# Reordering the front stage of an eight-core minGRU and expert kernel: input planes first on TensorE, two loads on ScalarE's queue, front planes split on VectorE

### What does this kernel compute?

```python
x_in = silu(einsum('bsd,de->bse', h, W1) + b1)       # h = layernorm(x) * (1 + ca) + sa, x is (4, 1024, 128)
x_skip = silu(einsum('bsd,de->bse', h, W2) + b2)     # 512 channels
z = sigmoid(einsum('bse,ef->bsf', x_in, Wz) + bz)
h_tilde = einsum('bse,ef->bsf', x_in, Wh) + bh
# scan over the sequence: h[t] = (1 - z[t]) * h[t-1] + z[t] * h_tilde[t]
x = x + ga * (einsum('bse,ed->bsd', x_skip + hscan, Wo) + bo)
h = layernorm(x) * (1 + cb) + sb
x_attn = layernorm(h) * ln_g + ln_b; x_attn = x_attn @ attn_w + attn_b + h
# 8 experts by position: gelu(x_attn @ w1[e] + b1[e]) @ w2[e] + b2[e]
x = x + gb * gelu(y @ next_w + next_b)
# sa, ca, ga, sb, cb, gb = six slices of silu(c) @ wmod; |ga| and |gb| are at least 0.25
```

### Which lines change?

TensorE: the zero products ahead of the front stage are 3 and 4 where they were 2; the input planes of the front half (high and low) come ahead of the modulation rows; the mean of the attention weights is taken ahead of the fourth block of the gate, not the third. Loads: the second x load and the first of wmod are issued from ScalarE's queue. VectorE: the front planes' high and low parts are both made on VectorE, each plane's beside the gate weight block of the same number; the attention weights are scaled ahead of the last gate block and their mean is subtracted right after the hidden weights' low parts. ScalarE: the own half's high parts are made here, and the hidden weights' high parts move to GpSimd.

```diff
@@ SyncE
             load_x(0)
-            load_x(1)
             sp.dma_start(cols[:], cols_d).then_inc(s_cols_in, 16)
-            sp.dma_start(wmod[:, 0:2 * D], wmod_d[:, 0:2 * D]).then_inc(s_wmod1_in, 16)
@@ GpSimd
-            xin_low(0, range(J))
+            split_hi("wh", range(J))
...
-            xin_low(1, range(J))
+            own_low()
@@ ScalarE
+            def own_high():
+                for j in range(J):
+                    act.wait_ge(s_xin, J + j + 1)
+                    nc.scalar.activation(xin_hi[:, j, N:], xin_plane(1, j), ACT.Copy).then_inc(s_xin_hi1, 1)
...
+            nc.scalar.dma_start(x_all[:, x_tiles(1)], x_in[:, x_tiles(1)]).then_inc(s_x_in[1], 16)
+            nc.scalar.dma_start(wmod[:, 0:2 * D], wmod_d[:, 0:2 * D]).then_inc(s_wmod1_in, 16)
...
+            input_planes(0, range(2))
             modulated(1)
-            input_planes(0)
+            input_planes(0, range(2, 4))
             input_planes(1)
             skip_planes()
+            own_high()
             load_table(ACT.Sigmoid)
-            split_hi("wh")
@@ VectorE
-            def xin_high(half, j):
-                dve.wait_ge(s_xin, J * half + j + 1)
-                nc.vector.tensor_copy(xin_hi[:, j, half * N:(half + 1) * N], xin_plane(half, j)).then_inc(s_xin_hi, 1)
+            def front_split(j):
+                dve.wait_ge(s_xin, j + 1)
+                nc.vector.tensor_copy(xin_hi[:, j, 0:N], xin[:, j]).then_inc(s_xin_hi, 1)
+                dve.wait_ge(s_xin_hi, j + 1)
+                nc.vector.tensor_tensor(xin_lo[:, j, 0:N], xin[:, j], xin_hi[:, j, 0:N], ALU.subtract).then_inc(s_xin_lo, 1)
...
             normalised1(2)
+            modulated_low(0)
             normalised1(3)
-            modulated_low(0)
+            dve.wait_ge(s_rows_psum, 1)
+            nc.vector.tensor_copy(mod_rows[:], bank[5][:, 0:3 * D + 1]).then_inc(s_rows, 1)
             dve.wait_ge(s_lb_psum, 1)
             nc.vector.tensor_copy(ab_part[:], bank[6][:, P:2 * P]).then_inc(s_ab, 1)
-            dve.wait_ge(s_rows_psum, 1)
-            nc.vector.tensor_copy(mod_rows[:], bank[5][:, 0:3 * D + 1]).then_inc(s_rows, 1)
+            front_split(0)
             split_lo("w2")
+            modulated_low(1)
             split_lo("wz", blocks=range(1))
-            modulated_low(1)
-            xin_high(0, 0)
-            xin_high(0, 1)
+            front_split(1)
             split_lo("wz", blocks=range(1, 2))
-            xin_high(0, 2)
-            xin_high(0, 3)
-            split_lo("wz", blocks=range(2, J))
-            for j in range(J):
-                xin_high(1, j)
+            front_split(2)
+            split_lo("wz", blocks=range(2, 3))
+            front_split(3)
+            nc.vector.tensor_scalar(raw["wa"][:], raw["wa"][:], cols[:, C_G:C_G + 1], None, ALU.mult).then_inc(s_wa_ready, 1)
+            split_lo("wz", blocks=range(3, J))
+            split_lo("wh")
+            dve.wait_ge(s_wa_mean, 1)
+            nc.vector.tensor_tensor(raw["wa"][:, 0], raw["wa"][:, 0], bank[0][:, 0:D], ALU.subtract).then_inc(s_wa_ready, 1)
...
-            nc.vector.tensor_scalar(raw["wa"][:], raw["wa"][:], cols[:, C_G:C_G + 1], None, ALU.mult).then_inc(s_wa_ready, 1)
             gate_rows()
-            split_lo("wh")
             gate_residual1()
             attention_bias()
-            dve.wait_ge(s_wa_mean, 1)
-            nc.vector.tensor_tensor(raw["wa"][:, 0], raw["wa"][:, 0], bank[0][:, 0:D], ALU.subtract).then_inc(s_wa_ready, 1)
@@ TensorE
-                    if i == 2:
+                    if i == 3:
                         mean_of_attention()
...
             modulation()
-            keep_busy(bank[0], 2)
+            keep_busy(bank[0], 3)
             pe.wait_ge(s_ident, 1)
             transpose_n1(0)
+            keep_busy(bank[0], 4)
+            input_planes_high(0)
+            input_planes_low(0)
             modulation_rows()
-            input_planes_high(0)
             shift_through_attention()
             transpose_n1(1)
-            input_planes_low(0)
             input_planes_high(1)
             input_planes_low(1)
             skip_planes()
```

More of the change, by code:

```diff
@@ L191, in build_program @@
         s_xin_psum, s_xin, s_xin_hi, s_xin_lo = sem("s_xin_psum"), sem("s_xin"), sem("s_xin_hi"), sem("s_xin_lo")
+        s_xin_hi1, s_xin_lo1 = sem("s_xin_hi1"), sem("s_xin_lo1")
         s_skip_psum, s_skip = sem("s_skip_psum"), sem("s_skip")
@@ L224, in expert, with x_tiles @@
             return PARTS[p].start // SLOT_TILES
+        x_in = x_d.rearrange("p (t d) -> p t d", d=D)
+        def x_tiles(k):
+            return slice(X_LOADS[k].start, X_LOADS[k].stop)
         def tile_cols(i):
@@ L270, in load_weight @@
                     sp.dma_start(raw[n][:, at], w_d[n].rearrange("p (b c) -> p b c", b=b)[:, at]).then_inc(loaded, 16)
-            x_in = x_d.rearrange("p (t d) -> p t d", d=D)
             def load_x(k):
-                tiles = slice(X_LOADS[k].start, X_LOADS[k].stop)
-                sp.dma_start(x_all[:, tiles], x_in[:, tiles]).then_inc(s_x_in[k], 16)
+                sp.dma_start(x_all[:, x_tiles(k)], x_in[:, x_tiles(k)]).then_inc(s_x_in[k], 16)
             load_x(0)
-            load_x(1)
             sp.dma_start(cols[:], cols_d).then_inc(s_cols_in, 16)
-            sp.dma_start(wmod[:, 0:2 * D], wmod_d[:, 0:2 * D]).then_inc(s_wmod1_in, 16)
             load_weight("w1")
@@ L312, in rsqrt, with own_low @@
                                         ).then_inc(s_rstd[n], 1)
[L314 to L319, removed]
+            def own_low():
+                for j in range(J):
+                    pool.wait_ge(s_xin_hi1, j + 1)
+                    nc.gpsimd.tensor_tensor(xin_lo[:, j, N:], xin_plane(1, j), xin_hi[:, j, N:], ALU.subtract
+                                            ).then_inc(s_xin_lo1, 1)
             def mixed_low(p, j):
@@ L398, in split_hi @@
             def split_hi(n):
-                for i in range(J) if n == "wh" else (slice(0, WEIGHTS[n][0]),):
-                    act.wait_ge(s_raw[n][i // 2 if n == "wh" else 0], 16)
-                    nc.scalar.activation(w_hi[n][:, i], raw[n][:, i], ACT.Copy, scale=WSCALE).then_inc(s_w_hi[n], 1)
+                act.wait_ge(s_raw[n][0], 16)
+                nc.scalar.activation(w_hi[n][:], raw[n][:], ACT.Copy, scale=WSCALE).then_inc(s_w_hi[n], 1)
             def modulated(half):
@@ L992, in gate_plane @@
                     if j == 0:
-                        pe.wait_ge(s_xin_lo, 2 * J)
+                        pe.wait_ge(s_xin_lo1, J)
                 elif grp == 2:
```

### What does the profiler show before the change?

How to read it: one execution, slowest core, us unless ns; L and a number is a source line. 1 busy time by engine, 2 the same in 40 slices (tenths; PEclk the granted TensorE clock), 3 DMA queues, 4 the chain that set the end, 5 groups by cost and what they waited for, 6 DMA issues and landing times.

```text
span 91.0 us, 2141 instructions; the slowest of 8 cores (88.7 to 91.0 us)
## 1 busy us (share of the span) xinstructions
PE 77.3 (85%) x607; PEld 50.7 (56%) x607; DVE 70.0 (77%) x188; ACT 45.5 (50%) x107; POOL 33.3 (37%) x53
## 2 busy tenths in 40 slices
PE   1956699899993099999999999999999957899960
PEld 0313346444440043444445888899999934688830
DVE  2454966899999999984787802997999999779951
ACT  4204420799999500598000373148247841568940
POOL 4035277158989800000000000053416655755500
PEclk9999555999999975999999999999999999579999
DMA  0689999895000000000000000000000000000011
GB/s 10 133 201 242 229 322 346 230 311 209 25 0 4 0 7 0 0 0 0 0 0 0 0 7 0 0 4 4 7 0 7 0 0 0 4 0 7 4 58 58
DMA packets 3467, 5.52 MB, mean 61 GB/s; under 512 B 512, under 2 KB 1792, under 8 KB 3456
## 3 DMA queue, kind: packets, MB, share of 16 engines
q1 hardware_dynamic: 3312, 5.33, 21.0%
q10 hardware_dynamic: 144, 0.07, 0.2%
HBM read 5.13 MB, written 0.26 MB: 59 GB/s over the span
## 4 chain that ended last, share of the span: by engine, by line
PE 56%; DVE 17%; issue 11%; DMA 7%; ACT 3%; SPq 3%; DVEq 0%; ACTq 0%
PE bank L915 11%; PE bank L911 11%; PE bank L912 11%; DMA wmod_sb<-wmod 7%; DVE xin_hi L594 4%; PE bank L939 3%; PE bank L943 3%; PE bank L1096 2%; DVE wz_lo L544 2%; PE bank L1146 2%; DVE hs L622 2%; PE bank L1078 2%; DVE bb L604 2%; PE bank L1086 1%; PE bank L1101 1%
## 5 line engine op out<-in xcount | busy, mean ns | idle before, releaser
L324 POOL TENSOR_TENSOR s_lo<-wh_raw,s_hi 128x128 f16<-128x128 f32 (+1 forms) x10 | 6.1, 606 | 33.4 <-ACT s_hi L443 33.4
L915 PE MATMUL bank<-xin_lo,wz_hi 128*128 128x128 f16 (+2 forms) x64 | 16.6, 284 | 0.0
L911 PE MATMUL bank<-xin_hi,wz_hi 128*128 128x128 f16 (+2 forms) x64 | 16.6, 284 | 0.0
L912 PE MATMUL bank<-xin_hi,wz_lo 128*128 128x128 f16 (+2 forms) x64 | 16.4, 281 | 0.0
L911 PE MATMUL bank<-xin_hi,wh_hi 128*128 128x128 f16 (+2 forms) x64 | 15.9, 272 | 0.0
L915 PE MATMUL bank<-xin_lo,wh_hi 128*128 128x128 f16 (+2 forms) x64 | 15.9, 272 | 0.0
L912 PE MATMUL bank<-xin_hi,wh_lo 128*128 128x128 f16 (+2 forms) x64 | 15.9, 272 | 0.0
L430 ACT ACTIVATE z<-bank,cols_sb 128x128 f32<-128x128 f32 (+2 forms) x16 | 7.6, 473 | 10.9 <-PE bank L915 10.9
L604 DVE SCALAR_TENSOR_TENSOR bb<-bank,bh,z 128x128 f32<-128x128 f32 (+2 forms) x16 | 7.5, 468 | 7.2 <-PE bank L915 7.2
L311 POOL TENSOR_TENSOR rstd<-var_eps,minus_half 128x2 f32<-128x2 f32 (+1 forms) x10 | 7.1, 715 | 10.2 <-DVE var_eps L563 10.2
L443 ACT ACTIVATE s_hi<-wh_raw 128x128 f16<-128x128 f32 (+1 forms) x12 | 4.0, 345 | 7.9 <-DVE wh_raw L630 7.9
(11 more groups left out here) (155 smaller groups left out, 181.9 us busy)
## 6 DMA issues: line engine op xcount, KB each, us to landing
wz_raw<-wz SPq DMA_DIRECT2D x2, 512.0 KB, 8.4
wh_raw<-wh SPq DMA_DIRECT2D x2, 512.0 KB, 11.6
w_raw<-w SPq DMA_DIRECT2D x2, 256.0 KB, 5.5
up_raw<-up SPq DMA_DIRECT2D x2, 256.0 KB, 10.8
dn_raw<-dn SPq DMA_DIRECT2D x2, 256.0 KB, 10.9
x_all<-x SPq DMA_DIRECT2D x2, 128.0 KB, 3.0
x_all<-x SPq DMA_DIRECT2D x1, 256.0 KB, 5.8
wmod_sb<-wmod SPq DMA_DIRECT2D x1, 256.0 KB, 6.0
```

The lines of the kernel that those rows point to most:

```text
L324: nc.gpsimd.tensor_tensor(s_lo[:, j, at], s32[:, j, at], s_hi[:, j, at], ALU.subtract).then_inc(s_s_lo[p][j], 1)
L911: nc.tensor.matmul(psum, w_hi[n][:, block, w_cols], v_hi, start=first, stop=False)
L912: nc.tensor.matmul(psum, w_lo[n][:, block, w_cols], v_hi, start=False, stop=False)
L915: return nc.tensor.matmul(psum, w_hi[n][:, block, w_cols], v_lo, start=False, stop=final)
```

### How fast was the old version?

| what | us |
|---|---|
| median of three runs (92.0 to 94.3) | 92.64 |
| the profiled execution, span of the slowest core | 91.0 |
| spans of the eight cores | 88.7 to 91.0 |
| TensorE busy | 77.3 (85%) |
| VectorE busy | 70.0 (77%) |
| ScalarE busy | 45.5 (50%) |
| GpSimd busy | 33.3 (37%) |
| TensorE's longest waits: scaled attention weights; zeros at the start; second and first part of wmod | 3.7; 1.9; 1.4; 1.0 |
| share of TensorE in the chain of waits | 56% |

### What was expected?

TensorE was taken to bound the kernel from the end of the front stage to about 60 us. The terms 5.8 - 0.3 - 0.4 gave 5.1 us saved, so 87.5 us, range 85.8 to 90.2.

### Faster or slower?

The edit saved 6.4% of the run time.

The changed kernel took 87.0 us (median of four runs, 86.2 to 87.7) against 93.07 us for the kernel before: a ratio of 0.936, 95% interval 0.930 to 0.941, or 6.0 us less. Measured again beside three other kernels the same code took 87.46 us against 92.64, ratio 0.932 (0.921 to 0.943). Ratios here leave disturbed executions out, which the medians hold (the 87.46 has one of 127.9 us among five, and is 86.9 without it), so the two can differ a little.

A forecast was written before the change was run, and what follows sets the result against it.

The forecast's parts named there:

- The cause: Front gate: TensorE stops 3.72 us for VectorE's product on the attention weights, behind four casts and two small operations.
- The first term: Front gate to hidden front: without the wait, hidden products begin at 33.1 us in place of 38.97, 5.8 us gained.
- The head: Before the front gate: reordered input planes and transposes may shift the own-half input; taken as 0.3 us lost.
- The prediction's doubt: Own-half input before the gate: up to 1.6 us later at half clock, or 1 us sooner if the clock holds.
- VectorE's backlog: Hidden planes: some 7 us of work left; first product about 4 us sooner, caught up by fourth plane, 0.4 us lost.
- the tail: End of the kernel: keeps its form and moves with the front, with no gain or loss of its own.
- The clock behind the stop: After the gate's stop: TensorE runs eight matmuls at half clock, 0.43 us each against 0.22, costing about 1.7 us.

### Why was the prediction right, and where its terms were off?

The prediction was 87.5 us within 85.8 to 90.2, faster; measured were 87.0 us, 6.0 less than before.

**The cause, as predicted.** TensorE stood still for 3.72 us in the middle of the front gate, because the scaling of the attention weights it needs stood behind four casts and two small operations in VectorE's program, and it ran its next eight products at half clock. In the changed kernel no wait is left there, and from the gate's first product to the first hidden product it is 10.58 us in place of 16.23. The main cause is the order of VectorE's program, in two places together: with only the scaling, the hidden weights' low parts and the mean's subtraction moved forward in the kernel before, it took 89.1 us, 4.1 us less than before (ratio 0.956, 0.941 to 0.970). With the scaling alone moved it took 93.17 us (ratio 1.006), since the stop, up to 4.6 us, then stood ahead of the hidden products.

**What made the queue ahead of the scaling so long, which the prediction did not ask.** In the kernel before the four casts, one small operation and the scaling itself ran while GpSimd did its own-half subtractions, and took 3.44, 1.11 and 1.18 us. With GpSimd idle a cast took 0.42 us, and the two others 0.15 and 0.28 us when they ran in the changed kernel with GpSimd idle. That is about 3.6 us more, an estimate from these rows, and the stop was 3.72. So the order put the scaling behind that work, and GpSimd running beside it may be what made the work last so long. With the scaling moved ahead it took 0.31 us, as it then came before the subtractions. No run changed GpSimd's work alone, so how much of the stop would go with it isn't shown.

**The first term, 5.8 us to the start of the hidden products, held.** From the gate's first product to the first hidden product it is 5.65 us less on the slowest core, and the hidden products begin 5.71 us earlier there. Between the medians of the cores they begin 5.25 us earlier, for the gate begins later.

**The head, taken as 0.3 us lost, was between even and 0.7 us lost.** The head is the part up to the own half's input planes: the zero products and the order of the planes on TensorE, ScalarE and VectorE. The gate began at 22.68 us against 22.74 on the slowest core, 0.24 us later on the latest core and 0.7 us later over the medians of the cores (22.35 against 21.66). Over all traces, the six with the old head have the median core at 21.4 to 22.3 us and the latest at 22.7 to 23.4, and the three with the new head and its zero products at 22.35 to 22.4 and 22.7 to 23.0: the new head costs the early cores some time and not the late ones. The prediction's doubt was whether the clock would fall between the first input planes and the own half's. It did not fall: it stayed at the full 2.4 GHz (granted 1.00) on all eight cores, where before it was at 0.50 on the slowest core between 10 and 16 us. But what the clock saved went into waits for the own half's high and low parts, 1.18 and 0.60 us. With the old head put back into the changed kernel, beside it on one chip, the median times were 87.50 and 87.46 us (86.9 without one execution of 127.9 us), and the hidden products began at 32.9 and 33.0 us over the medians of the cores. On another chip the old head took 88.56 us, and the new head without its zero products had a ratio of 0.950 (0.942 to 0.957) against 0.932 (0.921 to 0.943) beside it. So these times show no loss from the head, and a gain of up to 1.6 us isn't excluded.

**VectorE's backlog, taken as 0.4 us lost, cost nothing.** The prediction had VectorE reach the hidden planes only 4 us earlier, for the weight and gate work left to it, and catch up by the fourth plane. That step was mis-sized both ways. VectorE's first hidden product came 3.05 us earlier and not 4, for the hidden weights' low parts took 6.34 us where they had taken 2.49: they now run beside GpSimd's own-half subtractions (25.1 to 31.3 us). Nor did it catch up by the fourth plane: it began that one at 45.00 us, 11.74 us after the first hidden product, where it was 10.70 us before. Yet from the first hidden product to the first residual sum it was 26.81 us after and 26.80 before. TensorE sets that stretch, and VectorE had caught up at the own half's first plane (50.57 us, after 3.12 us of idle) before anything waited for it. So 0.4 of the 0.9 us between the 5.1 us forecast and the 6.0 measured are this term. The rest isn't in the front: between the medians of the cores the first residual sum comes 5.25 us earlier and the spans are 6.0 us shorter (90.35 to 84.35), and the difference lies behind that sum, where the prediction had the tail only move. What makes it isn't shown; the granted clock there differs from core to core. That the sum came so close to the measured time is in part luck.

**What the prediction left out: the whole gain needs the relief of VectorE too.** It counted the subtraction as ready in time and named only the scaling. With the own half's casts back on VectorE in the changed kernel, the subtraction ended 2.0 us later, six of eight cores waited 0.4 to 0.95 us ahead of the hidden products, and the kernel took 88.98 us (ratio 0.956, 0.941 to 0.972). Of the 6 us, then, 4.1 are the order. The other 1.9 are shared by the work taken off VectorE, whose part the waits show, the head, and the loads and the later mean product, which no run took back alone. How they divide isn't settled, as the times come from different chips and their intervals overlap. On one chip, the kernel before with the new order took 89.1 us and the changed kernel with the old head 88.56, only 0.5 us less, while their median cores spanned 86.2 and 84.7 us: the work taken off VectorE shows on the median core more than on the slowest one.

**The clock behind the stop as a cost by itself, 1.7 us, was right for a core and too much for the kernel.** With products of zeros in the stop, it was 5.4 to 5.8 us from the mean product to the first hidden product on six cores, where it had been 7.1 to 7.2 us on most. The kernel took 93.02 us (ratio 0.993, 0.984 to 1.002), 0.6 us less: on two cores the clock was near 0.81 through the gate anyway, one of them was the slowest, and the slowest of eight sets the time. There the zeros also ran on for about 1.2 us after the scaled weights were ready, so the clock isn't all that was in the way.

### What carries over to other kernels?

When an engine stops for a small operation, look for what stands ahead of it in the other engine's fixed order before moving work between engines: two small operations and one group of weight splits, moved forward within VectorE's program, gave 4.1 of 6 us here. Ask too why what stands ahead takes as long as it does. Follow every later consumer of the same chain, as moving one link alone only moved the stop. And an engine's gain at the head of a stage is lost when the next wait belongs to another engine. On several cores, weigh a remedy for the clock by the slowest core and not by the median one.

### What did the runs show of the hardware?

Besides full and half, the clock has a third value in these rows. With the zero products in the stop, cores 4 and 5 had a granted clock of 0.83 between 22 and 33 us, and microsecond by microsecond it read 0.81 from 24 to 38 us. TensorE was busy all the time from 22 to 43 us, and the clock was back at 1.00 from 39 us, so neither the fall nor the return answers to idling. The Trainium skill, page "TensorE: Matmul & The Clock Gate", section "Seeing it yourself", describes a current limit that takes a die to 13/16 of the clock when three of its cores run dense products. The level agrees with the 0.81; that it takes the whole die does not, for cores 6 and 7 of the same die show 1.00 in that stretch of the same profile. With VectorE's order alone changed, all four cores of that die read 0.81 from 24 to 37 us, as the page has it.

The low part of a weight block, an operation with two operands in SBUF, took 0.62 us alone (four in 2.49 us in the kernel before, GpSimd idle) and 1.6 us beside GpSimd's subtractions (four in 6.34 us after). The Trainium skill, page "GPSIMD Engine Reference", section "Specifications", has the two engines share their way to SBUF and contend when VectorE reads two tensors there or runs in a two-port performance mode. This trace agrees for two tensors. Operations that read one tensor were slowed too: a cast took 0.42 us alone and 0.84 us beside GpSimd (four in 3.35 us with the own half's casts back on VectorE). In which mode they ran isn't shown. The kernel before has the same in front of its stop, VectorE first and then GpSimd:

```profile
25.91 3.44 DVE L594 CAST xin_hi<-hs 128x512 f16<-128x512 f32 x4
29.27 1.11 DVE L795 TENSOR_SCALAR minus_bz<-cols_sb 128x4 f32<-128x4 f32 x1
30.30 0.15 DVE L796 TENSOR_SCALAR bh<-cols_sb 128x4 f32<-128x4 f32 x1
```

```profile
26.58 4.89 POOL L318 TENSOR_TENSOR xin_lo<-hs,xin_hi 128x512 f16<-128x512 f32 x4 [0.43 <-DVE xin_hi L594]
```

The operation on 128x4 elements took 1.11 us there and 0.15 us in the changed kernel, at 31.97 us, with GpSimd idle.
